# Perceiver layer with cross-attention on one core: context split in one piece, first mixing group started in parts, attention step lists reordered

## What was changed

Three lists are reordered, and `mixing` is rewritten for its first two groups. In the lists of ScalarE and VectorE the two halves of the context split, C0 and C1, now stand next to each other, ahead of X0; X0, X1, T6 and Q move behind or around them. In `mixing`, group 0 waits for seven split projections instead of eight, does three of the four contraction steps of its own first half and three of the first half of group 1, and only then waits for the eighth. Group 1 then has the rest. The number of matmuls stays the same.

```diff
-ATTENTION = ["K0", "A2-", "K1", "S0", "S1", "A3-", "K2", "S2", "K3", "S3", "T0", "V0", "S4", "O", "S5", "V1", "T1",
-             "T2", "S6", "S7", "V2", "T3", "T4", "V3", "T5", "T6", "A0", "A1", "T7"]
-ATTENTION_DVE = ["K0", "X2-", "M0", "K1", "X3-", "R0", "M1", "M2", "K2", "R1", "L", "M3", "R2", "K3", "T0", "R3",
-                 "M4", "O", "M5", "V0", "R4", "T1", "V1", "M6", "T2", "M7", "R5", "R6", "T3", "R7", "V2", "T4", "V3",
-                 "Q", "T5", "C0", "X0", "T6", "C1", "T7", "X1"]
+ATTENTION = ["K0", "A2-", "K1", "S0", "A3-", "S1", "K2", "S2", "K3", "T0", "S3", "S4", "V0", "O", "S5", "V1", "S6",
+             "T1", "T2", "V2", "S7", "T3", "T4", "V3", "T5", "T6", "A0", "A1", "T7"]
+ATTENTION_DVE = ["K0", "X2-", "M0", "K1", "R0", "X3-", "M1", "M2", "K2", "R1", "L", "R2", "M3", "K3", "R3", "T0",
+                 "O", "M4", "M5", "V0", "M6", "R4", "T1", "V1", "T2", "R5", "M7", "R6", "T3", "T4", "V2", "R7", "V3",
+                 "T5", "C0", "C1", "T6", "X0", "X1", "T7", "Q"]
 ATTENTION_ACT = ["K0", "X2-", "K1", "X3-", "E0", "K2", "E1", "H", "E2", "K3", "T0", "E3", "Q", "V0", "E4", "T1",
-                 "V1", "T2", "E5", "E6", "T3", "E7", "V2", "T4", "V3", "T5", "C0", "T6", "X0", "C1", "T7", "X1"]
+                 "V1", "T2", "E5", "E6", "T3", "T4", "V2", "E7", "V3", "T5", "C0", "C1", "X0", "X1", "T6", "T7"]
...
             def mixing(b, first, bank):
                 if bank == 0:
-                    pe.wait_ge(kv_lo, b * 8 + 8)
+                    pe.wait_ge(kv_lo, b * 8 + 7)
                 if not (first and bank < 2):
                     pe.wait_ge(a_out, b * 8 + 2 * bank - 2)
-                for n, m in enumerate((4 * (bank // 2) + bank % 2, 4 * (bank // 2) + bank % 2 + 2)):
+                def part(k, n, tiles):
+                    m = 4 * (k // 2) + k % 2 + 2 * n
                     pe.wait_ge(pt_lo_done, b * 8 + m + 1)
-                    for kt in range(C):
-                        last = pe.matmul(mix[bank % 2][:, 256 * n:256 * n + 256],
+                    for kt in tiles:
+                        last = pe.matmul(mix[k % 2][:, 256 * n:256 * n + 256],
                                          v_both[:, kt, m, :, :].rearrange("p l n -> p (l n)"), pt_both[:, :, m, kt, :],
                                          start=kt == 0, stop=kt == C - 1)
+                    return last
+
+                if bank == 0:
+                    part(0, 0, range(C - 1))
+                    if not first:
+                        pe.wait_ge(a_out, b * 8)
+                    part(1, 0, range(C - 1))
+                    pe.wait_ge(kv_lo, b * 8 + 8)
+                    part(0, 0, range(C - 1, C))
+                else:
+                    part(bank, 0, range(C - 1 if bank == 1 else 0, C))
+                last = part(bank, 1, range(C))
                 last.then_inc(a_mm, 1)
```

## The computation

```python
def _L0_xattn_ref(q, k, v, mask, wq, bq, wk, wv, bv, wf, bf):
    qh = (q @ wq + bq).reshape(bs, -1, N_HEAD, D_K).transpose(0, 2, 1, 3)
    kh = (k @ wk).reshape(bs, -1, N_HEAD, D_K).transpose(0, 2, 1, 3)
    vh = (v @ wv + bv).reshape(bs, -1, N_HEAD, D_K).transpose(0, 2, 1, 3)
    attn = jnp.einsum('bhqd,bhkd->bhqk', qh, kh) / temperature
    attn = jnp.where(mask[:, None, :, :] == 0, -jnp.inf, attn)
    attn = jax.nn.softmax(attn, axis=-1)
    out = jnp.einsum('bhqk,bhkd->bhqd', attn, vh)
    return out.transpose(0, 2, 1, 3).reshape(bs, -1, D_MODEL) @ wf + bf
x = x + _L0_xattn_ref(_layernorm(x), ctx_1024, ctx_1024, mask, ...)
x = x + _L0_attn_ref(_layernorm(x), ...)
x = x + _L0_ffn_ref(_layernorm(x), ...)
```

## The kernel as it stood

| what | value |
|---|---|
| median of 3 runs (lowest, highest) | 1209.35 us (1208.75, 1209.57) |
| profiled execution, its own time / its span | 1208.2 us / 1206.5 us |
| TensorE matmul busy | 1071.5 us, 89% |
| VectorE busy | 904.8 us, 75% |
| ScalarE busy | 594.6 us, 49% |
| from 300 to 450 us (attention): TensorE / VectorE / ScalarE busy | 144.03 / 128.83 / 100.19 of 150 us |
| the same stretch, granted TensorE clock | 1.00 |
| step A0 of two batches in turn begins at | 444.98 us and 479.89 us |

### One profiled run, no edit

How to read it: one execution, slowest core, us unless ns; L and a number is a source line. 1 busy time by engine, 2 the same in 40 slices (tenths; PEclk the granted TensorE clock), 3 DMA queues, 4 the chain that set the end, 5 groups by cost and what they waited for, 6 DMA issues and landing times.

```text
span 1206.5 us, 18056 instructions
## 1 busy us (share of the span) xinstructions
PE 1071.5 (89%) x5460; PEld 904.3 (75%) x5461; DVE 904.8 (75%) x1723; ACT 594.6 (49%) x1092; POOL 175.5 (15%) x180
## 2 busy tenths in 40 slices
PE   4899999999999999999986778853999999999991
PEld 3678877878878878878876778742788888888881
DVE  5688888888888888888887989947367666565544
ACT  3577666677666677666653322222144543343420
POOL 2500000000000000000003313331011111101100
PEclk9999999999999999999998878865999999999996
DMA  7100111110111100111012100234145556256106
GB/s 262 44 29 17 45 43 43 43 38 6 43 43 43 43 15 29 43 43 43 1 63 87 70 1 0 74 135 168 68 175 182 217 182 237 96 183 227 35 17 227
DMA packets 19443, 101.39 MB, mean 84 GB/s; under 512 B 3344, under 2 KB 3344, under 8 KB 12240
## 3 DMA queue, kind: packets, MB, share of 16 engines
q1 hardware_dynamic: 16288, 90.74, 20.9%
q0 software_dynamic: 3120, 10.23, 2.6%
HBM read 91.78 MB, written 9.18 MB: 84 GB/s over the span
## 4 chain that ended last, share of the span: by engine, by line
PE 72%; DVE 19%; issue 4%; ACT 2%; DMA 2%; POOL 0%; DVEq 0%; ACTq 0%; SPq 0%; POOLq 0%
PE proj L1264 10%; PE proj L1266 10%; PE proj L1265 10%; DVE ctx_lo L796 3%; PE gate L1264 3%; PE gate L1265 3%; PE gate L1266 3%; PE up L1266 3%; PE up L1265 3%; PE up L1264 3%; PE y_ps L1264 3%; PE y_ps L1266 3%; PE y_ps L1265 3%; PE turn L1356 3%; PE mix L1312 3%
## 5 line engine op out<-in xcount | busy, mean ns | idle before, releaser
L796 DVE TENSOR_TENSOR w_lo<-w_raw,w_hi 128x2048 fp32r<-128x2048 f32 x46 | 104.0, 2290 | 44.2 <-ACT w_hi L730 38.9
L637 ACT ACTIVATE keys<-proj 64x512 fp32r<-64x512 f32 x128 | 75.8, 592 | 111.2 <-PE proj L1266 109.5
L417 POOL TENSOR_TENSOR qbd_lo<-qT,qbd_hi 32x256 fp32r<-32x256 f32 x64 | 46.7, 729 | 489.0 <-PE score L1347 485.1
L730 ACT ACTIVATE w_hi<-w_raw 128x2048 fp32r<-128x2048 f32 x48 | 90.0, 1910 | 51.1 <-PE y_ps L1266 29.3
L1264 PE MATMUL proj<-ctx_hi,wk_hi 128*128 128x512 f32 x256 | 103.3, 403 | 11.8 <-DVE ctx_lo L796 11.0
L796 DVE TENSOR_TENSOR keys<-proj,keys 64x512 fp32r<-64x512 f32 x128 | 88.1, 688 | 30.0 <-ACT keys L637 27.5
L765 ACT ACTIVATE gate_tanh<-gate 128x512 f32<-128x512 f32 x38 | 22.8, 600 | 166.7 <-PE up L1266 166.7
L1264 PE MATMUL proj<-wv_hi,ctx_hi 128*128 128x512 f32 x256 | 103.3, 403 | 0.0
L1266 PE MATMUL proj<-wv_hi,ctx_lo 128*128 128x512 f32 x256 | 100.6, 393 | 0.0
L1265 PE MATMUL proj<-wv_lo,ctx_hi 128*128 128x512 f32 x256 | 100.3, 392 | 0.0
L1265 PE MATMUL proj<-ctx_lo,wk_hi 128*128 128x512 f32 x256 | 100.1, 391 | 0.0
(11 more groups left out here) (256 smaller groups left out, 2767.6 us busy)
## 6 DMA issues: line engine op xcount, KB each, us to landing
w_raw<-in_gate_up SPq DMA_DIRECT2D x16, 2048.0 KB, 7.7
ctx_raw<-in_ctxT SPq DMA_DIRECT2D x16, 1024.0 KB, 5.3
w_raw<-in_down SPq DMA_DIRECT2D x16, 1024.0 KB, 4.8
mask_raw<-in_mask SPq DMA_DIRECT2D x32, 128.0 KB, 5.1
w_raw<-results SPq DMA_DIRECT2D x8, 512.0 KB, 7.3
resid<-in_x SPq DMA_DIRECT2D x2, 1024.0 KB, 7.8
l_raw<-in_wk SPq DMA_DIRECT2D x2, 1024.0 KB, 5.9
normed_rows<-xn SPq DMA_DIRECT2D x8, 256.0 KB, 6.5
```

The lines of the kernel that those rows point to most:

```text
L637: nc.scalar.activation(keys[own, j, half, :], proj[u % 2][own, :], ACT.Copy).then_inc(kv_hi, 1)
L730: nc.scalar.activation(hi, raw, ACT.Copy).then_inc(piece_hi[n], 1)
L796: return nc.vector.tensor_tensor(out_lo, whole, hi.bitcast(F32), ALU.subtract)
```

## Expected

TensorE was taken to bound the attention stage. Its two waits, 18.6 us together, less allowances left about 1.1 us a batch over 14 to 15 batches, 16 us; 1209.35 less 16 is 1193 us, between 1188 and 1202.

## Timing with the edit

Faster: a run takes 1.7% less time than it did.

| | before | after |
|---|---|---|
| median (lowest, highest), 4 runs each | 1209.05 us (1208.00, 1209.57) | 1187.80 us (1187.13, 1188.27) |
| ratio, 95% interval | | 0.9825 (0.9808 to 0.9842) |
| profiled execution, its own time / span | 1208.2 / 1206.5 us | 1188.27 / 1186.5 us |
| step A0 of batch 1 and of batch 15 (of 16) begins at | 81.94 and 590.12 us | 81.30 and 567.96 us |
| one batch, mean of those 14 | 36.30 us | 34.76 us |

The change takes 21.25 us off. In the profiled executions 0.6 us is gained before the first A0, 21.5 us in the 14 batches after it (1.54 us each), and 2.2 us is given back behind that: 20.0 us of span. The profiled executions are single ones, so their difference and that of the medians need not agree to the last microsecond.

The account below looks back on a forecast made before the run.

Parts of the forecast that it names:

- TensorE bounds the attention stage, and its idle time is two waits of every batch: Attention stage, 300 to 450 us: TensorE busy 144.03 of 150 us, nearly all idle time in two waits per batch.
- Both lie on the path that sets the end: Waits for second context half and last values: both set the end, since each TensorE list runs on without another gap.
- Together the two waits are 18.6 us: First projection's context wait, 14 times for 10.1 us, plus first mixing group's values wait, 15 times for 8.5 us.
- The values wait vanishes whole: First mixing group: six mixing matmuls, about 0.84 us, now stand where 0.57 us was idle.
- The wait for the context goes too: Middle of first projection: VectorE has the second half near 448.05 instead of 449.62; TensorE wants it near 448.2.
- The other moves count as zero: Moves of S1, S3, S7 and R7 shift work for which VectorE, busy 128.83 of 150 us, has slack: zero.
- A tenth of a microsecond may appear ahead of the first half: Before the first projection: TensorE, 0.57 us earlier, may wait a tenth of a microsecond for the first context half.
- 0.1 us for the third mixing group, whose X0 now comes later: Third mixing group comes 1.2 us earlier, near 449.9, while X0 moves to about 449.8; 0.1 us a batch allowed.
- The way to the other side: VectorE's list waits in its own order; two new 0.8 us waits a batch give 1213 us; slower by over 0.2%: 0.05.

## Looking back

### Why the prediction was right about the two waits and short in its size

The forecast was 1193 us, between 1188 and 1202; measured were 1187.8 us, against 1209.05 before, just under the range.

The main cause of the measured outcome: the first projection of each batch no longer stalls in its middle for the second half of the split context, because VectorE now splits both halves back to back. With the two halves moved together, and only the steps right behind them reordered, the kernel took 1193.6 us, 15.2 us less. The rest is the mixing that starts before the last values are split: together with the context's move it gave 1188.2 us, the full change within the measurement. Alone, it gave 1208.1 us, nothing that can be measured (ratio 0.9995, 0.9986 to 1.0005).

- **TensorE bounds the attention stage, and its idle time is two waits of every batch.** Right. Both are gone from the list of waits but for one of 0.2 us, and TensorE went from 144.0 to 149.8 busy us of 150.
- **Both lie on the path that sets the end.** Wrong for the wait for the values, as long as the other was there. With the new mixing alone it was gone, and a batch still took 36.30 us: the wait for the second context half grew from 0.72 to 1.17 us, and 0.3 us more appeared ahead of the projection. That half was released by a chain from the last value projection through VectorE's list, which doesn't pass through the mixing. Since the change removes both waits, this didn't spoil the sum.
- **Together the two waits are 18.6 us.** This is the step that failed in the sum. It took 0.72 and 0.57 us a batch from the idle that the trace shows before a matmul. That idle is counted from the modelled end of the matmul before, whose 0.40 us overlaps a successor that would have started 0.23 us after it: 0.17 us are hidden there. The first matmul after a stall then held up the next by 0.33 instead of 0.23 us: 0.10 us more. 0.72 + 0.17 + 0.10 is 0.99 us, and by the starts K0 went from 3.84 to 2.85 us, 0.99 as well. The context's move alone bore it out: a batch took 1.03 us less in its trace, where idle time gave 0.72. For the values, the distance from T5 to A0 fell by 0.80 us with the new mixing, where idle time said 0.57. By the starts the two stalls took 1.79 us a batch, not 1.29. Of the second's 0.80 us only a part reached the time of a batch: on top of the context's move the new mixing took a batch from 35.27 to 34.86 us.
- **A matmul's duration and the distance of starts.** By the Trainium skill, "Perfetto Trace Analysis", section "Tensor Engine Instruction (MATMUL, LD_WEIGHTS)", the reported end of a matmul is computed from the instruction's size and not observed. The trace agrees in that matmuls of one shape away from a stall have near-constant durations of 0.39 to 0.40 us at starts 0.23 us apart. By the Trainium skill, "TensorE: Matmul & The Clock Gate", section "Single matmul latency", one bf16 matmul of 512 columns at the full clock lasts (398 + 512)/2.4, or 379 ns. By its section "Back-to-back issue gap" the isolated gap to the next is 216 ns, and in a sustained stream with weight loads about 131 ns. For the fp32r operands here, each matmul with its own weight load, the trace has 0.23 us, near the first figure and not the second. An estimate from the page's 379 and 216 ns for the part hidden by overlap is 0.16 us; the rows have 0.17.
- **The values wait vanishes whole.** Nearly: 6 mixing matmuls now stand where TensorE waited. They don't quite reach, as A0 and A1 went from 1.99 to 2.15 us. They stayed at 2.00 with the same mixing in the old order, so the 0.15 us come with the earlier start, not with the pieces: the seventh matmul, the first that needs the last values, starts 0.05 us late, and the one behind it another 0.10 us.
- **The wait for the context goes too.** Right: in the boundary of the profile after, the second half is split at 432.83, and TensorE comes to it at 433.24.
- **The other moves count as zero.** Right for the time, not in detail. In the old order the second transpose of the pair T5, T6 was held up: its weight loads show 0.23 us of idle, under "issue". They resume at 443.75, behind VectorE's split of T4, which ends at 443.63 and frees the PSUM tile that T6 writes. The new order, which splits T4 ahead of V2, ends that (1.02 to 0.79 us), and 0.15 us of it returns in the mixing. A batch gains 0.10 us in the trace, 1.4 us over 14. But in the last batch the scores' wait for the row maximum is 2.8 us (2.7 with the old mixing) where it was 2.0 in the old order, and from the 15th to the 16th mixing the full change takes 1.7 us more than the kernel without the other moves (with a granted clock of 0.66 between 595 and 600 us, where the other kernel had 1.00). Between the medians (1188.2 and 1187.8) 0.4 us are left, inside the noise.
- **A tenth of a microsecond may appear ahead of the first half.** The right wait, too small: 0.30 us (T7 to K0, 0.36 to 0.66). The forecast moved TensorE 0.57 us earlier; by the starts it was about 0.9. TensorE now waits for a chain that goes from the last value projection through ScalarE's copies and VectorE's first context split, 3.84 us long. In the kernel with the context together and the new mixing, but all other steps in the old order, it was 3.93 us, and a batch took 0.10 us longer. There Q, of 0.42 us, stands ahead of the split in VectorE's list; no run moves Q alone.
- **0.1 us for the third mixing group, whose X0 now comes later.** Not there within a batch: the group starts 0.23 us behind K0's last matmul, without a wait. The wait shows up once, in the last batch, where no context split and no K0 cover it:

```profile
608.41 0.38 ACT L607 ACTIVATE partly<-mix 64x256 f32<-64x256 f32 x1 [0.22 <-PE mix L1313]
608.69 1.06 ACT L646 ACTIVATE pt_both<-turn 128x512 fp32r<-128x512 f32 x2
...
609.30 0.69 DVE L796 TENSOR_TENSOR pt_both<-turn,pt_both 128x512 fp32r<-128x512 f32 x1 [1.84 <-ACT pt_both L646]
...
610.35 0.61 DVE L920 TENSOR_TENSOR aT<-mix,partly 32x128 f32<-32x128 f32 x2
...
611.01 3.05 PE L1313 MATMUL mix<-pt_both,v_both 128*128 128x256 f32 x16 [2.20 <-DVE aT L920]
```

  ScalarE copies T6's probabilities only after X1, VectorE waits 1.84 us for that copy, and X0 stands behind T6 in its list. So A2 waited 2.2 us for X0, and A0 to A2 went from 2.78 to 4.93 us. Behind the 15th mixing the kernel loses 2.2 us although it gains a boundary of 1.5 us there, so some 3.8 us are lost. This wait is 2.2 of them, the longer wait of the scores 0.8; the rest is not separated (the lower granted clock after the wait of the scores belongs to it). No kernel with another tail was run.
- **The way to the other side**, two new waits of 0.8 us a batch from VectorE's own order, did not come in the batches, where VectorE rose to 135.4 busy us of 150. One of its two, T6 waiting for a copy that ScalarE makes only after X1, came once, in the last batch.

The stretches as measured: 0.99 + 0.80 + 0.23 gained, less 0.15 and 0.30, is 1.57 us a batch. They add up along TensorE's list, but are not separate causes: while K0 waits for its first half, an earlier mixing only makes that wait longer. The mean over 14 batches is 1.54 us, 21.5 us in all. With 0.6 us gained before them and 2.2 us lost behind, the spans differ by 20.0 us, and the medians by 21.25. The forecast had 1.1 us a batch and no end effect. That it came so near its range is in part luck, as the loss at the end, which it didn't see, took back part of what it had priced too low.

### What to carry to other kernels

Price a TensorE stall by the distance of matmul starts against the unstalled rate, not by the idle time that is shown: here 0.99 against 0.72 us, and 0.80 against 0.57 us. Where one iteration has two waits on the same engine, first ask whether what releases the later one depends on the work behind the earlier. If it doesn't (here VectorE's list ran on past the mixing), removing the earlier alone only lengthens the later, and the later must go first: the same edit was worth nothing alone and 5.5 us afterwards. And look at the last iteration by itself: a step that the next iteration's work covers has no cover there.

### What the runs showed of the hardware that was not expected

The stall in the middle of the projection cost more than its idle time at both of its edges: the overlap of a matmul with its successor was lost (0.17 us), and the second start came 0.33 instead of 0.23 us after the first. TensorE shows as 149.75 of 150 us busy while VectorE was at 90% (135.4 of 150) in strict list order. By the starts TensorE still comes 0.30 us late to the first projection and loses 0.15 us in the mixing of every batch: durations with modelled ends cover such short waits, and the busy share doesn't show them.
